# The two half sums of an FFN unit, added by VectorE instead of GpSimd

## What was changed

The addition of the two half sums moves from GpSimd, where it stood at the last position of a unit, to VectorE, directly behind the last part's addition. VectorE waits there for its own two additions. In the table of ScalarE's places `hn`, one pass over 128x512, moves from position 0 of a slot to position 15 of the slot before; at that position it stands ahead of `r` in ScalarE's order.

```diff
-    "T_act": (-4, 1), "qn_act": (-5, 13), "exp": (0, 11), "hn": (2, 0), "r": (1, 15), "hhi": (2, 6),
+    "T_act": (-4, 1), "qn_act": (-5, 13), "exp": (0, 11), "hn": (1, 15), "r": (1, 15), "hhi": (2, 6),
...
-                    if pos % 4 == 3 and is_unit(u):
-                        wait(pool, part_dve, 2 * u + 2)
-                        pool.tensor_tensor(ybuf[:, u % 2, :], ybuf[:, u % 2, :], vhalf[:, :], ALU.add
-                                           ).then_inc(v_ready, 1)
...
                     if pos % 4 == 3 and is_unit(u):
                         add_part(u, 3)
+                        wait(dve, part_dve, 2 * u + 2)
+                        dve.tensor_tensor(ybuf[:, u % 2, :], ybuf[:, u % 2, :], vhalf[:, :], ALU.add).then_inc(v_ready, 1)
```

## What the kernel has to compute

```python
x = x + mlstm(layernorm(x), ctx, ctx, ...)          # 8 heads of 64, per sequence
h = layernorm(x) * gamma + beta
w1 = ((q1 - 128).reshape(4, 128, 2048) * s1[:, None, :]).reshape(512, 2048)
y = silu(h @ w1 + b1)
w2 = ((q2 - 128).reshape(16, 128, 512) * s2[:, None, :]).reshape(2048, 512)
return x + 0.5 * (y @ w2 + b2)
```

## Where the time went without the edit

| | |
|---|---|
| median of 3 executions | 1845.37 us |
| profiled execution | 1843.41 us, its span 1841.6 us |
| TensorE matmul (PE) | 1750.6 us, 95% of the span |
| VectorE (DVE) | 1344.3 us, 73% |
| ScalarE (ACT) | 1187.8 us, 65% |
| GpSimd (POOL) | 1150.1 us, 62% |
| PE busy from 300 to 1800 us, by stretches of 300 us | 293.11, 292.49, 292.13, 295.25, 294.10 us |
| granted TensorE clock, the same stretches | 1.00 each |

### One profiled run, no edit

The page is one execution under the profiler, slowest core; times in us unless marked ns, Lnnn a source line. Parts: engine busy times, 40 slices in busy tenths (PEclk is TensorE's granted clock), DMA queues, the critical chain, the costliest instruction groups (busy, mean ns, idle before and its releaser), DMA issues.

```text
span 1841.6 us, 31238 instructions
## 1 busy us (share of the span) xinstructions
PE 1750.6 (95%) x10724; PEld 1358.6 (74%) x10724; DVE 1344.3 (73%) x2993; ACT 1187.8 (65%) x2072; POOL 1150.1 (62%) x994
## 2 busy tenths in 40 slices
PE   6769999999999999999999999999999999999998
PEld 4557677777778777787777777787777877778776
DVE  3577887777777777777777778777778777777754
ACT  4566766666666666767666676666667666666654
POOL 1348776666757666565666666676676666666654
PEclk7779999999999999999999999999999999999999
DMA  4433231221312122131212213121221312212110
GB/s 135 136 105 118 84 115 47 64 81 46 98 47 83 50 81 81 35 98 58 75 58 81 81 35 98 53 79 60 67 84 41 103 47 64 70 44 68 45 46 24
DMA packets 100029, 132.72 MB, mean 72 GB/s; under 512 B 11440, under 2 KB 44272, under 8 KB 99872
## 3 DMA queue, kind: packets, MB, share of 16 engines
q1 hardware_dynamic: 96000, 130.06, 22.5%
q10 hardware_dynamic: 3872, 0.68, 0.2%
HBM read 97.14 MB, written 33.55 MB: 71 GB/s over the span
## 4 chain that ended last, share of the span: by engine, by line
PE 75%; DVE 9%; ACT 4%; POOL 4%; issue 4%; DVEq 3%; ACTq 1%; POOLq 0%
PE zpsum L989 30%; PE ypsum L974 23%; PE bank L1144 6%; PE bank L1131 3%; PE bank L1105 3%; PE bank L1119 2%; PE bank L1046 2%; PE bank L1079 2%; POOL ybuf L443 1%; POOL ylo L426 1%; PE bank L1070 1%; DVE dmat L767 1%; DVE gate_e L903 1%; PE bank L1024 1%; PE bank L1030 1%
## 5 line engine op out<-in xcount | busy, mean ns | idle before, releaser
L426 POOL TENSOR_TENSOR ylo<-ybuf,yhi 128x512 fp32r<-128x512 f32 x256 | 329.3, 1286 | 297.1 <-ACT yhi L546 296.7
L974 PE MATMUL ypsum<-hhi,w 128*128 128x512 f32 x1024 | 446.1, 436 | 31.2 <-DVE ybuf L747 13.4
L443 POOL TENSOR_TENSOR ybuf<-ybuf,vhalf 128x512 f32<-128x512 f32 x256 | 358.0, 1398 | 75.1 <-DVE vhalf L747 74.7
L989 PE MATMUL zpsum<-w2h,yhi 128*128 128x512 f32 x1024 | 401.5, 392 | 2.5 <-POOL ylo L426 2.5
L974 PE MATMUL ypsum<-hlo,w 128*128 128x512 f32 x1024 | 402.6, 393 | 0.0
L989 PE MATMUL zpsum<-w2l,yhi 128*128 128x512 f32 x1024 | 401.3, 392 | 0.0
L989 PE MATMUL zpsum<-w2h,ylo 128*128 128x512 f32 x1024 | 400.2, 391 | 0.0
L532 ACT ACTIVATE ybuf<-ypsum,b1c,s1c 128x512 f32<-128x512 f32 x256 | 198.4, 775 | 286.3 <-PE ypsum L974 202.8
L747 DVE SCALAR_TENSOR_TENSOR ybuf<-ypsum,s1c,ybuf 128x512 f32<-128x512 f32 x256 | 191.4, 748 | 151.9 <-PE ypsum L974 91.1
L974 PEld LDWEIGHTS ypsum<-hhi,w 128*128 128x128 f32 x1024 | 192.7, 188 | 124.9 <-issue 33.3
L542 ACT ACTIVATE vhalf<-ypsum,s1c 128x512 f32<-128x512 f32 x256 | 176.0, 687 | 139.5 <-PE ypsum L974 138.5
(11 more groups left out here) (161 smaller groups left out, 2662.4 us busy)
## 6 DMA issues: line engine op xcount, KB each, us to landing
vaug<-in_ctx_dram SPq DMA_DIRECT2D x64, 256.0 KB, 3.4
xres<-in_x_dram SPq DMA_DIRECT2D x64, 256.0 KB, 2.7
resid_scratch<-xres SPq DMA_DIRECT2D x64, 256.0 KB, 2.1
rin<-resid_scratch SPq DMA_DIRECT2D x64, 256.0 KB, 4.3
out_dram<-rin SPq DMA_DIRECT2D x64, 256.0 KB, 3.2
xin<-in_x_dram SPq DMA_DIRECT2D x60, 256.0 KB, 2.7
cin<-in_ctx_dram SPq DMA_DIRECT2D x60, 256.0 KB, 2.7
early_x<-in_L_ffn_fc_q_dram SPq DMA_DIRECT2D x16, 256.0 KB, 3.5
```

Source lines behind the costliest of these rows:

```text
L426: pool.tensor_tensor(ylo[:, (u - 1) % YD, :], ybuf[:, (u - 1) % 2, :], yhi[:, (u - 1) % YD, :].bitcast(F32), ALU.subtract).then_inc(ylo_re ...
L443: pool.tensor_tensor(ybuf[:, u % 2, :], ybuf[:, u % 2, :], vhalf[:, :], ALU.add).then_inc(v_ready, 1)
L974: last = pe.matmul(ypsum[k % 2][:, :], w1[:, k, j * P:(j + 1) * P], ht[:, n % 2, k, :], start=ht is hhi, stop=ht is hlo)
L989: last = pe.matmul(zpsum[m][:, :], yt, wt[:, j, :], start=j == 0 and wt is w2h and yt.tensor is yhi[:, 0, :].tensor, stop=j == NJ - 1 and ...
```

## Timing with the edit

Run time went up by 1.3%.

The changed kernel takes 1869.55 us (median of four executions, 1865.52 to 1870.25) against 1845.15 us of the kernel before on the same chip (also four executions): the ratio is 1.0126, with a 95% interval of 1.0113 to 1.014. That is 24.4 us slower.

The account below looks back on a forecast made before the run. TensorE was taken to set the pace from 300 to 1800 us, busy 292 to 295 of every 300. The terms +5 - 3 - 3.5 gave about 1.5 us off 1845.4; it predicted 1843.5 us, range 1832 to 1857.

Parts of the forecast that it names:

- TensorE's longer waits for VectorE: TensorE's waits for VectorE, busier by the added pass, were to grow by some 5 us over the whole run.
- the crowded stretch: VectorE's longest busy stretch, positions 4 to 11 of a slot: 0.3 us more TensorE wait in 64 slots, 19 us, about 1858.
- The price of the pass: VectorE's one more 128x512 pass, the addition, estimated at 0.75 us from the SiLU pass between SBUF tiles (739 ns).
- What comes back on VectorE: VectorE's 1,336 ns pass on line 844, without GpSimd's addition beside it, may lose up to 0.6 us a slot.
- ScalarE's relief: TensorE's waits for ScalarE were to shrink by about 3 us, the tanh getting its input earlier and blocking ScalarE's queue less.
- The end: At the kernel's end the circle of waits through GpSimd opens: 2.5 us from about 17 units, 1 us from the last.

## Review

### Why the prediction was wrong

The prediction was 1843.5 us in a range of 1832 to 1857, most likely within 0.2% or faster; the kernel took 1869.55 us, 24.4 us more than before. (Its own sum, 1.5 us off 1845.4, gives 1843.9; the 0.4 us don't matter.)

**The main cause** is the place of the addition in VectorE's fixed order, directly behind the addition of the last part. The work of a chunk fills a slot of 16 positions, and the addition stands at positions 3, 7, 11 and 15. With nothing changed but its place, the addition put behind VectorE's other work of the same position, the kernel took 1843.46 us, a ratio to the kernel before of 0.9994 (0.9984 to 1.0004). Moving it at position 7 alone gave 1855.96 us, and at position 11 alone 1859.54 us. At position 7 it then stands behind `hlo`, four short passes that read the PSUM bank which the second product of the gates writes next; at position 11 it stands behind the sum with the residual and the statistics of that sum.

**The step that failed** is the one that sized TensorE's longer waits for VectorE: "by some 5 us over the whole". By the last chunk the changed kernel lay 29.2 us behind. The prediction took the waits that TensorE's matmuls had before and let them grow a little. But that list holds only what had run out of slack already. At position 7 the gates' product began 0.05 us after `hlo` had ended (1386.68 against 1385.51 + 1.12, in us from the start), and its matmuls did not stand in the list at all: 0.69 us of addition ahead of `hlo` became a new wait of 0.77 us, 13 times and 10.1 us from 300 to 1800 us. The sign was in the trace of the kernel before, in the list of the weight loads: those of this product waited for `hlo` 12 times, 5.6 us in all. At position 11 the way is less clear. The loss shows in no wait of the matmuls, but the weight loads of the first product wait for VectorE 44 times in the changed kernel and 18 times with the addition late at that position. The prediction did name the crowded stretch "around positions 4 to 11" as the strongest way to the other side; it gave it 0.3 us a slot and 1858 us, too small a size and just outside its own range.

**The price of the pass** was sized too low: 0.75 us from the SiLU pass, measured 978 ns from 300 to 1800 us. It was not this that decided: with the addition late, VectorE still worked 1519.7 us of a span of 1840.6 (1344.3 before the change), and the time was that of the kernel before.

**What comes back on VectorE** had the right number by luck. The pass that adds the residual was forecast to lose up to 0.6 us a slot because GpSimd's addition would no longer run beside it, and it fell from 1,336 to 740 ns. But with the addition on VectorE and late, GpSimd adds nothing either, and the pass took 1,371 ns beside GpSimd's pass for `ylo`. In the changed kernel it runs later, behind the addition, and no longer meets `ylo`. The SiLU pass went the other way, from 739 to 852 ns.

**ScalarE's relief**, 3 us from fewer waits for its first part, did not come: 7.3 us after, 7.4 before, in 13 waits each.

**The end** was right in mechanism and nearly in size. Before, the units of the end went around through GpSimd in 4.67 us each; this circle opened, and a unit took TensorE's 4.52 us. Between the last chunk and the end 2.6 us came back (29.2 less 26.6), where 3.5 had been forecast.

**The earlier `hn`**, the other half of the change, was not priced at all. With the addition on VectorE and `hn` at its old place the kernel took 1881.11 us, so the move of `hn` saved about 11.6 us of a loss that would have been 35.5. The traces suggest why (TensorE's waits for `qT` and `hlo`, 8.6 us, stand in that kernel's list and not in the changed kernel's); how it acts without the addition was not tried.

What stays open: of the loss, 9.5 us fall before chunk 12, where the start's weight passes share VectorE, and of these only the sum is shown (with the addition late, the product of scores and weights of chunk 12 starts at 338.3 us, as before). How much of that is waits and how much the lower granted clock of the start was not taken apart.

### What to carry to other kernels

An empty place in the list of matmul waits isn't slack. Before a pass goes into a busy engine's fixed order, look in the timeline at what stands right behind that place: when does it end, and when does its reader on the bounding engine start? Look at the waits of the weight loads too, which can show a tight place before the matmuls do. Here the kernel with the same pass a few instructions later in the same queue took the time of the kernel before (1843.46 us against 1845.59), and with the pass directly behind its input it took 24.4 us more; both had `hn` at its new place.

### What the runs showed of the hardware

**Two SBUF inputs beside GpSimd.** VectorE's addition of two 128x512 tiles took 692 ns on average, at most 695, in the 62 of 256 cases in which no GpSimd pass ran beside it, and 1,084 ns on average in the other 194 (worked out from the start times and lengths in the changed kernel's trace). A pass of the same size with one input in PSUM, line 743, kept its 747 ns in the changed kernel, as before (748). The Trainium skill, in GPSIMD Engine Reference, section Key points, says that GpSimd shares its SBUF interfaces with VectorE and contends with VectorE instructions that have two SBUF inputs; the trace agrees. With an extra pass of two SBUF inputs on VectorE and GpSimd still adding, GpSimd's addition went from 1,397 to 1,772 ns, so it is stretched too.

**The clock behind a wait.** In three slots with gates a wait of 1.26 to 1.28 us for `vhalf` was followed by the lower of TensorE's two levels; in the eleven other slots with gates from 300 to 1800 us a wait as long or longer was not. TensorE's matmuls in the changed kernel, at one of the three:

```profile
655.44 0.55 PE L972 MATMUL ypsum<-hhi,w 128*128 128x512 f32 x1 [1.28 <-DVE vhalf L743]
655.78 0.63 PE L972 MATMUL ypsum<-hlo,w 128*128 128x512 f32 x1
656.21 0.63 PE L987 MATMUL zpsum<-w2h,yhi 128*128 128x512 f32 x1
656.64 0.63 PE L987 MATMUL zpsum<-w2l,yhi 128*128 128x512 f32 x1
```

The starts lie 0.43 us apart, 0.22 to 0.23 elsewhere (1410.76, 1410.99 and 1411.21 on the timeline, say), and the granted clock of the 10 us from 650 is 0.83: part of it at 1.2 GHz, the rest at 2.4. After such a stretch the chunk was about 1.6 us late (chunk 23 to 24 took 29.28 us, the like chunk 19 to 20 took 27.70). In the kernel before, every stretch of 10 us from 160 to 1800 us was granted 1.00. These few us are no main cause: with the addition late the same 13 waits are there, one of them followed by the lower clock (0.83 from 1620 to 1630 us), and there is no loss. With the addition late at position 7 alone there are three such stretches, as in the changed kernel. Two stretches more or less are some 3 us, by the 1.6 us above, an estimate.
